# Expert numbers of the written-out expert steps: one load each, or packed words of eight and ten

### What is the reference?

```
h = tokens(x)                                  # 128 images x 169 tokens x 128
h = h + attention(layernorm(h))                # causal, per image
xt = layernorm(h)
probs = softmax(xt @ Ws + bs)                  # 8 experts
routes = argmax(probs)                         # one expert for each token
y[t] = gelu(xt[t] @ W1[routes[t]] + b1[routes[t]]) @ W2[routes[t]] + b2[routes[t]]
h = h + y * max(probs)
```

### Which lines change?

A second packing, of eight numbers to a word, is made of the 16 early slots by VectorE in the attention, one step after the early table, in a part of the table that is not used otherwise. TensorE loads a word at the slots 0 and 8 (early words), 16 and 24 (words of ten, as in the loop), and one at slot 82 behind the loop; the written-out steps take their numbers from these by shift and mask. The early table now has one more copy ahead of it.

```diff
+                    if n == TABLE_AT + 1:
+                        plan.early_words(dve)
...
         def early_table(dve):
             dve.wait_ge(s_early_row, 1)
+            link(dve, nc.vector.tensor_copy(xs[:, 0, 0:EARLY_SLOTS], early_ps[:, 0:EARLY_SLOTS]))
             nc.vector.tensor_copy(table[:, 0:2, 0:EARLY_SLOTS], early_ps.rearrange("p (n s) -> p n s", n=2)).then_inc(s_early, 1)
+
+        def eights(dve, slots):
+
+            for m, n in enumerate((1, 2, 4)):
+                width = slots + 1 - 2 * n
+                link(dve, nc.vector.scalar_tensor_tensor(out=xs[:, m + 1, 0:width], in0=xs[:, m, n:n + width],
+                                                         scalar=float(EXPERTS ** n), in1=xs[:, m, 0:width],
+                                                         op0=ALU.mult, op1=ALU.add))
+
+        def early_words(dve):
+            eights(dve, EARLY_SLOTS)
+            width = EARLY_SLOTS - SHORT + 1
+            nc.vector.tensor_copy(table[:, 2, WORDS:WORDS + width], xs[:, 3, 0:width]).then_inc(s_early_words, 1)
...
+        def load_word(at, digits):
+            return pe.value_load(table[0:1, 2, bass.ds(at, 1)], min_val=0, max_val=EXPERTS ** digits - 1)
...
+        def load_straight(s):
+
+            if s in (0, SHORT):
+                if s == 0:
+                    pe.wait_ge(plan.s_early_words, 1)
+                straight[s] = load_word(WORDS + s, SHORT)
+            elif s in (EARLY_SLOTS, EARLY_SLOTS + 8, SLOTS - RUN):
+                if s == EARLY_SLOTS:
+                    pe.wait_ge(plan.s_words, 1)
+                straight[s] = load_word(s - EARLY_SLOTS, RUN)
 
         def expert_of(i, j):
             if isinstance(i, int):
-                return self.expert(pe, SLOT_UNROLL * i + j)
+                s = SLOT_UNROLL * i + j
+                first = max(at for at in straight if at <= s)
+                return (straight[first] >> 3 * (s - first)) & (EXPERTS - 1)
...
                 transposes(i, j - 1)
+            if isinstance(i, int):
+                s = SLOT_UNROLL * i + j
+                load_straight(s - 2 if s < SLOTS else SLOTS - RUN if s == SLOTS else None)
             if live(2):
                 up(i, j - 2, expert_of(i, j - 2))
```

More of the change, by code:

```diff
@@ L74 @@
 WORDS = LATER - RUN + 1
+SHORT = 8
 OUT_RING = 8
@@ L1436, in __init__ @@
         s_col, s_row, self.s_later, self.s_words = sem("later_columns"), sem("later_row"), sem("later_table"), sem("words")
+        self.s_early_words = s_early_words = sem("early_words")
         self.s_fill = s_fill
@@ L1536, in words @@
         def words(dve):
[L1538 to L1542, removed]
+            eights(dve, LATER)
             link(dve, nc.vector.tensor_copy(wi[:, 1, :], xs[:, 1, RUN - 2:RUN - 2 + WORDS]))
@@ L1560, in __init__ @@
             early_count, early_columns, early_shares, early_row_of_columns)
+        self.early_words = early_words
         self.early_table, self.count, self.jumps, self.later_columns = early_table, count, jumps, later_columns
@@ L1831, in down @@
             last.then_inc(s_down, 1)
-        words = [None, None]
+        words, straight = [None, None], {}
+        def load_word(at, digits):
+            return pe.value_load(table[0:1, 2, bass.ds(at, 1)], min_val=0, max_val=EXPERTS ** digits - 1)
         def load_words(i):
-            if words[0] is None:
-                pe.wait_ge(plan.s_words, 1)
             for half in range(2):
-                at = self.PEEL - self.LAST + 8 * half - EARLY_SLOTS
-                words[half] = pe.value_load(table[0:1, 2, bass.ds(SLOT_UNROLL * i + at, 1)], min_val=0,
-                                            max_val=EXPERTS ** RUN - 1)
+                words[half] = load_word(SLOT_UNROLL * i + self.PEEL - self.LAST + 8 * half - EARLY_SLOTS, RUN)
+        def load_straight(s):
[7 more added lines that the diff above has]
+                straight[s] = load_word(s - EARLY_SLOTS, RUN)
         def expert_of(i, j):
             if isinstance(i, int):
-                return self.expert(pe, SLOT_UNROLL * i + j)
+                s = SLOT_UNROLL * i + j
+                first = max(at for at in straight if at <= s)
+                return (straight[first] >> 3 * (s - first)) & (EXPERTS - 1)
             half, k = divmod(j - self.PEEL + self.LAST, 8)
```

### What does the profiler show before the change?

One profiled execution on the slowest core, in us unless ns is written; L12 is line 12 of the kernel. 1 busy time (PEld: TensorE's weight loads), 2 busy tenths in 40 slices (PEclk: granted clock), 3 DMA queues, 4 the chain that ended last, 5 costly groups with the idle time before them and its releaser, 6 DMA issues.

```text
span 876.0 us, 26445 instructions
## 1 busy us (share of the span) xinstructions
PE 795.2 (91%) x7933; PEld 721.2 (82%) x7934; DVE 676.6 (77%) x2563; ACT 628.3 (72%) x1381; POOL 556.5 (64%) x660
## 2 busy tenths in 40 slices
PE   3789999999599999999999899799989999999993
PEld 3779999998388888888888788577779989898992
DVE  5889999999668575676766666787668888888882
ACT  1868999998665555566665564677769989898991
POOL 3749999999204407456473576775556667687663
PEclk9799999999699999999999899899999999999997
DMA  8979888893314223323331225243223322333210
GB/s 348 418 310 335 295 325 313 313 332 112 124 38 131 70 67 111 91 81 99 92 99 50 77 84 137 77 121 85 73 66 85 96 70 81 83 90 91 70 45 1
DMA packets 71673, 122.32 MB, mean 140 GB/s; under 512 B 11890, under 2 KB 59467, under 8 KB 68744
## 3 DMA queue, kind: packets, MB, share of 16 engines
q1 hardware_dynamic: 59144, 98.09, 34.0%
q0 software_dynamic: 12416, 22.87, 7.9%
HBM read 85.86 MB, written 36.12 MB: 139 GB/s over the span
## 4 chain that ended last, share of the span: by engine, by line
PE 61%; DVE 5%; issue 4%; ACT 2%; POOL 0%; DVEq 0%; ACTq 0%; POOLq 0%
PE bank L1301 5%; PE bank L1829 5%; PE bank L1808 5%; PE bank L1828 5%; PE bank L1830 5%; PE bank L1809 4%; PE bank L1810 4%; PE bank L1359 4%; PE bank L1334 4%; PE bank L1337 3%; PE bank L1796 2%; PE bank L1822 2%; PE bank L1280 2%; PE bank L1282 2%; PE bank L1281 2%
## 5 line engine op out<-in xcount | busy, mean ns | idle before, releaser
L932 POOL DMA_INDIRECT rows_by_expert<-attn_payload,attn_row_index x171 | 172.1, 1006 | 174.3 <-DVE attn_row_index L1216 124.9
L1661 POOL DMA_INDIRECT out<-hnT x184 | 196.2, 1066 | 97.3 <-DVE hnT L1727 53.8
L1692 ACT ACTIVATE hnT<-bank,b_sb 128x256 f32<-128x256 f32 x368 | 144.0, 482 | 0.7 <-PE bank L1810 0.7
L692 PE MATMUL bank<-tok_scaled_weights,tok_x_row 128*128 128x128 f32 x1192 | 140.6, 275 | 0.3 <-ACT tok_scaled_weights L362 0.3
L692 PEld LDWEIGHTS bank<-tok_scaled_weights,tok_x_row 128*128 128x128 f32 x1192 | 138.9, 192 | 1.7 <-DVE tok_scaled_weights L606 0.6
L1828 PE MATMUL bank<-w_hi,hnT 128*128 x736 | 133.9, 219 | 0.0
L1830 PE MATMUL bank<-w_hi,hnT 128*128 x736 | 132.3, 219 | 0.0
L1829 PE MATMUL bank<-w_lo,hnT 128*128 x736 | 132.2, 218 | 0.1
L1744 DVE TENSOR_TENSOR hnT<-hnT 128x1024 f16<-128x1024 f32 x92 | 112.7, 1225 | 19.2 <-ACT hnT L1701 16.7
L450 POOL TENSOR_SCALAR tok_scaled_weights<-tok_w,tok_gamma 128x128 f32<-128x128 f32 x169 | 114.9, 692 | 13.1 <-PE bank L677 9.2
L362 ACT ACTIVATE tok_scaled_weights<-tok_w,tok_gamma 128x128 f32<-128x128 f32 x358 | 113.5, 394 | 2.9 <-PE bank L692 2.8
(11 more groups left out here) (225 smaller groups left out, 2031.2 us busy)
## 6 DMA issues: line engine op xcount, KB each, us to landing
tok_x_row<-x_tiles SPq DMA_DIRECT2D x11, 3328.0 KB, 12.2
hnT<-rows_by_expert SPq DMA_DIRECT2D x92, 132.0 KB, 2.2
h_rows<-tok_h_row SPq DMA_DIRECT2D x13, 832.0 KB, 12.4
hnT<-x_img SPq DMA_DIRECT2D x7, 1352.0 KB, 17.1
attn_h_in<-h_rows SPq DMA_DIRECT2D x42, 192.0 KB
attn_w_ffn_f<-w SPq DMA_DIRECT2D x8, 512.0 KB, 4.1
tok_x_row<-x_tiles SPq DMA_DIRECT2D x2, 1536.0 KB, 30.5
out<-hnT POOLq DMA_INDIRECT x184
```

What stands on the lines that cost most here:

```text
L692: last = nc.tensor.matmul(o, tile(t, k), wg[:, t % 4, k, :], start=False, stop=k == TILES_IN - 1 and i == n - 1)
L932: nc.gpsimd.indirect_dma_start(out=kept.by_expert[:, :], out_offset=bass.IndirectOffsetOnAxis(ap=idx[0:rows, b % 4, TILES * j + k:TILES * ...
L1661: nc.gpsimd.indirect_dma_start(out=self.out[:, :], out_offset=bass.IndirectOffsetOnAxis(ap=pay[:, j % SLOT_UNROLL, k, D + 3:D + 4].bitcast ...
L1692: last = nc.scalar.activation(g[:, j % 2, c, :], up_ps[j % 2][c // 2][:, c % 2 * SLOT:(c % 2 + 1) * SLOT], ACT.Gelu, bias=kept.b1[:, bass. ...
```

### How fast was the old version?

| | before |
|---|---|
| median of 3 runs | 880.8 us (879.31 to 880.96) |
| profiled execution: its time / its span | 878.11 us / 876.0 us |
| busy share of the span: PE, DVE, ACT, POOL | 91%, 77%, 72%, 64% |
| first bias matmul of `down` (L1822), and the 25th | 562.32 us, 655.64 us |
| last matmul of the down products (L1828 row) starts | 861.9 us |
| VectorE's later columns (L1462 to L1525), first to last start | 577.44 to 578.85 us |
| VectorE's later words (L1540 to L1546), first to last start | 588.45 to 589.75 us |
| last scatter of rows (L932); first store of results (L1661) on POOL | 572.94 us; 574.23 us |

### What did the forecast say?

TensorE sets the pace in the 28 written-out expert steps, its matmuls not filling it because number loads leave holes. 21 - 4 - 2 - 1 + 0.5, about 14.5 us gained, gives 866.3 us, between 861.5 and 873.

### Faster or slower?

The kernel now needs 0.51% less time.

The kernel with the change took 874.16 us (median of 20 runs, 869.65 to 881.15) against 879.59 us before (20 runs): a ratio of 0.9949, 95% interval 0.9934 to 0.9965. It is faster by 5.4 us, a little over a third of the 14.5 us that were forecast, and the time lies above the forecast range.

A forecast was written before the change was run, and what follows sets the result against it.

The forecast's parts named there:

- The rival that the holes belong to the written-out code itself: Written-out expert steps: holes not from loads; 56 shifts and masks and early chain add some 4 us, 885 us; slower 0.02.
- 24 steps at the loop's pace: Down steps ahead of the loop: 93.3 us, 3.89 each, would take 72 at the loop's pace; 21 in the sum.
- the plan that VectorE computes in the same steps: Steps 6 to 10: VectorE's later plan keeps these five near 3.7 us and holds back about 4 us.
- the four loads that remain: Loads put back ahead of the loop: about 0.5 us each, 2 us off the gain.
- VectorE's new chain in the attention: Attention stage, filled by TensorE: new chain and extra copy ahead of the early table add at most 1 us.
- behind the loop: Tail: 6 loads taken away, 1 put back; gives back about 0.5 us.
- The sum: Whole kernel: 21 - 4 - 2 - 1 + 0.5, about 14.5 us gained.

### Why was the prediction wrong?

The forecast was 866.3 us, with 861.5 to 873 as its range; measured were 874.16 us.

*The mechanism.* It was said that two loads of an expert's number in each written-out step leave holes between TensorE's matmuls, that shift and mask do not, and that the steps would fall from 3.86 us to the 2.99 of a step in the loop. They did. The rival that the holes belong to the written-out code itself is refuted by the same steps.

*The size of the gain.* Ahead of the loop 15 us net were forecast (21 for 24 steps at the loop's pace, less 4 for the plan that VectorE computes in the same steps and 2 for the four loads that remain); 16.5 were measured (93.3 us before, 76.8 after). VectorE's plan work did hold steps back: three steps took 3.90, 5.19 and 3.29 us instead of 2.99, 3.4 us together. Two of the remaining loads cost nothing: around the words of slots 16 and 24 the steps stay at 2.99 us each. The one for slot 8 did cost: it stood behind a wait of 0.99 us for VectorE's table, and TensorE was idle for another 0.53 us behind the load, both within the step of 5.19 us. So one load in eight steps is hidden while TensorE has matmuls at hand, and two in every step were not. A term was missing: the step with the loop's beginning took 4.18 us, 1.2 more than a step of the loop (5.01 before). The 1 us allowed for VectorE's new chain in the attention does not show (the experts began at 548.8 us, 549.5 before), and behind the loop 1.0 us was won, 0.5 forecast (25.2 us from the loop's last branch to the end, 26.2 before).

*The step that failed.* The sum stopped where the loop begins: without a reason given, it put at nothing any change in the time of the loop itself, whose work was not touched. The change removed 91 instructions from TensorE's stream, 90 of them ahead of the loop, and so moved the loop's code. At its new place TensorE's branch back to the head of the loop had to wait for its instructions to be fetched again, 4.3 and 4.5 us instead of 0.2, at two of three rounds in the profiled run; behind each of these waits TensorE's clock stood at 0.50 for some microseconds. Each cost 6.4 us more than a short branch, 12.9 us together, which is most of what the written-out steps had won.

*How it is shown.* With the change kept and 91 empty instructions added near the start of TensorE's stream, which only wait for a semaphore already set and put the loop's code back where it was, all branches were short and the kernel took 864.1 us against 879.6 before: 15.5 us faster, where 14.5 had been forecast. With 45 such instructions it took 883.5 us, with three long branches. The kernel before, with its loop moved by 180 such instructions, took 899.4 us, with three long branches and no packed word in it; of the 19.8 us that it lost, some 6 lie ahead of the experts. So the measured gain of half a per cent is two effects: the packed words give some 16 to 18 us, and the loop's new place takes most of it back.

TensorE's clock as the cause, its denser work bringing the clock down, is ruled out: with the 91 instructions the work was as dense and the clock stayed at 1.00 through the loop, and in the kernel before, moved by 180, the clock fell without denser work (0.52 in the 5 us window behind its first branch back). In each of the eight long branches of the profiles the idle time began first and the half clock followed; none of the seven short branches back was followed by it.

The Trainium skill, "Runtime: NRT & Kernel Launch", section "Instruction fetch mechanics", says that instructions come in blocks of 16 KiB, 256 instructions each, that TensorE's memory for them holds 2048, and that a taken branch to a place outside the current window waits for a fetch. The trace agrees with the first, 16 KB packets of the instruction queue 256.0 instructions apart, and with the last, 3.5 to 4.6 us for a branch whose target was gone. The page gives that window as two pages; here a loop of 6.4 blocks went back to its head three times without a fetch, and the measurement decides. By the page's 2048 instructions, an estimate: eight blocks hold such a loop if it touches seven blocks and one is fetched ahead, and not if it touches eight; no run here shows how many blocks stay.

### What carries over to other kernels?

An edit ahead of a loop moves the loop's code, and a long loop (here 1,631 instructions of TensorE) can go from never being fetched again to being fetched in every round; so after any edit look at the time of the loop's branch on each engine and at the packets of the instruction queue inside the loop, before the difference is put down to the edit. A register load that stands alone between many matmuls can be hidden, as one in eight steps was here; two in each step of 39 matmuls were not: pack the numbers. Where a gain falls short by more than its terms allow, compare also the stretches that the edit did not touch.

### What did the runs show of the hardware that was not expected?

In the kernel before, a load of one number into a TensorE register takes 0.30 us by itself, and with the register operations that follow it about 0.6 us (at 594.756 us the load starts, at 595.347 its last operation ends); two in a step of 39 matmuls were enough to slow the step from 2.99 to 3.86 us.

A branch back whose target had to be fetched again took 3.5 to 4.6 us on TensorE's sequencer, a short one 0.21 to 0.25. With the idle time of 4.3 to 5.5 us that came of it the clock fell to 0.50; the 1.2 us of a short branch left it at 1.00.

The changed kernel took 883.5 us with 45 empty instructions near the start of TensorE's stream and 864.1 us with 91: 2.2% for moving the loop by 46 instructions (its first branch back is instruction 13,301 of that stream in the one, 13,347 in the other).
